# Attention whose exponentials read scores computed a second time, key-major

### What does this kernel compute?

```python
# x (8, 512, 256); adapter: hidden + relu(hidden @ w_down[b]) @ w_up[b], weights scaled by the condition
mu = jnp.mean(x, axis=-1, keepdims=True)
var = jnp.mean(jnp.square(x - mu), axis=-1, keepdims=True)
xn = (x - mu) * jax.lax.rsqrt(var + LN_EPS) * gamma + beta
qkv = jnp.einsum('bne,fe->bnf', xn, w_qkv)
q, k, v = jnp.split(qkv, 3, axis=-1)          # to_heads: (b, 16, 512, 16)
q = to_heads(q) * d ** (-0.5)
sim = jnp.einsum('bhqd,bhkd->bhqk', q, k)
sim = jnp.where(causal_mask, neg, sim)
attn = jax.nn.softmax(sim, axis=-1)
out = jnp.einsum('bhqk,bhkd->bhqd', attn, v)
x = x + out                                   # then: x = x + ffn(cond2(x))
```

### Which lines change?

The exponentials no longer read the query-major scores; these serve only for the maxima. The maxima of four heads are transposed by one matmul, split into three bf16 rows (VectorE, GpSimd) and sent by three DMAs of ScalarE's queue into three rows below the 96 query rows; the key rows have ones there. Eight heads later TensorE multiplies keys by queries with 99 rows, which gives key-major scores minus the maximum; ScalarE's exponentials write the operand of the value product directly. GpSimd sets the part above the diagonal to zero. A column of ones in the values gives the row sums. Transposes of the exponentials and VectorE's copies are gone. The projections have new places over 29 heads, the query and key buffers have three half-sequence slots, and the loop over sequences is unrolled.

```diff
-STEPS = ("MD", "MU", "DN", "UP0", "UP1", "XT0", "XT1", "QK0", "QK1", "V0", "V1", "QK2", "QK3")
-SLOTS = (("MD",), ("MU",), ("DN",), ("UP0",), ("UP1",), ("LN", "XH"), ("XT0",), ("XT1",), ("QK0",), ("QK1",),
-         ("V0",), ("V1",), ("QK2",), ("QK3",), (), ())
+PROJECT = {"MD": -13, "MU": -12, "DN": -11, "UP0": -10, "UP1": -9, "LN": -4, "XH": -4, "XT0": -3, "XT1": -1,
+           "QK0": 1, "QK1": 2, "QK2": 8, "V0": 9, "V1": 10, "QK3": 11}
+FIRST_OUT, FIRST_IN, SECOND_OUT, NEXT_ROWS = 3, 8, 12, -26 + 16
 S_UNITS = (((3, 0),), ((2, 0), (0, 384)), ((1, 0),))
 UNIT_DONE = (1, 3, 4)
 T_UNITS = (((0, 0),), ((1, 0), (3, 384)), ((2, 0),))
+HEAD_LAG = 8
...
-    qs = sb("qs", [KROWS, H, S], BF16)
-    ks = sb("ks", [KROWS, H, S], BF16)
-    COL = 32
+    qs = sb("qs", [KROWS + SHIFT, RINGS, HALF, S], BF16)
+    ks = sb("ks", [KROWS + SHIFT, RINGS, HALF, S], BF16)
     vh = [sb(f"vh{i}", [P, NQ, H, COL]) for i in range(2)]
-    nmax = sb("nmax", [P, 2, NQ])
-    probs = sb("probs", [P, 2, PACK])
+    nmax = sb("nmax", [P, 2, GH * NQ])
+    shift_p = sb("shift_p", [GH * NQ, 2, SHIFT, P], BF16)
+    shift_r = sb("shift_r", [GH * NQ, 2, P])
     probs_t = sb("probs_t", [P, 2, GH, PACK])
...
+    STEPS = range(min(PROJECT.values()) - H, HEADS + LAG + GH)
+    at_step = {s: [] for s in STEPS}
+    for n in range(B):
+        for name, lead in PROJECT.items():
+            at_step[H * (n - 1) + lead].append((n, name))
+    def shift_of(s):
+        q, left = divmod(s - GH - 1, GH)
+        return q if left == 0 and 0 <= q < HEADS // GH else None
+    def weighed(s):
+        g, left = divmod(s - LAG - GH, GH)
+        return g if left == 0 and 0 <= g < HEADS // GH else None
...
+                since(sp, t_full, 3 * (first - RINGS * HALF + HALF))
                 sp.wait_ge(stack_out[half], 16 * (n + 1))
-            def half_in(half):
-                hh = slice(half * HALF, (half + 1) * HALF)
+                slot = ring(first)
                 q_d, k_d = k.stack_d[half, 0], k.stack_d[half, 1]
+                for row, a in enumerate(Q_PARTS):
+                    sp.dma_start(qs[row * HD:(row + 1) * HD, slot, :, :], q_d[a].rearrange("(d h) s -> d h s", d=HD)
+                                 ).then_inc(stack_in[half], 16)
...
+            def shift_split(q):
+                pool.wait_ge(proj_free, proj(q, "SH") + 1)
+                g.tensor_copy(shift_p[:, q % 2, 1, :], shift_r[:, q % 2, :]).then_inc(shift_second, 1)
+                pool.wait_ge(shift_second, q + 1)
+                g.tensor_tensor(shift_p[:, q % 2, 2, :], shift_r[:, q % 2, :], shift_p[:, q % 2, 1, :], ALU.subtract
+                                ).then_inc(shift_done, 1)
+            def clear_future(g):
+                tile = probs_t[:, g // GH % 2, g % GH, :]
+                pool.wait_ge(exp_done, 3 * (g + 1))
+                first = tile[:, 0:2 * S].rearrange("p (u n) -> p u n", u=2)[:, :, 0:P]
+                g_ = nc.gpsimd
+                first = bass.AP(first.tensor, first.offset, [first.ap[0], (S, 3), (1, P)])
+                g_.affine_select(out=first, in_=first, compare_op=ALU.is_ge, fill=0.0, base=0,
+                                 pattern=[[0, 3], [1, P]], channel_multiplier=-1).then_inc(future_cleared, 1)
+                last = tile[:, S + (S - P):2 * S]
+                g_.affine_select(out=last, in_=last, compare_op=ALU.is_ge, fill=0.0, base=0,
+                                 pattern=[[1, P]], channel_multiplier=-1).then_inc(future_cleared, 1)
...
+            def scores(g):
+                i, h = divmod(g, H)
                 if h % HALF == 0:
-                    pe.wait_ge(stack_in[h // HALF], 96 * (i + 1))
+                    pe.wait_ge(stack_in[h // HALF], STACK * (i + 1))
                 for u, unit in enumerate(S_UNITS):
-                    since(pe, exp_done, 4 * (g - 1) + UNIT_DONE[u])
+                    since(pe, max_ready, 4 * (g - 1) + UNIT_DONE[u])
                     for qt, at in unit:
                         nc.tensor.matmul(s_b[u][:, at:at + (qt + 1) * P],
-                                         qs[:, h, qt * P:(qt + 1) * P], ks[:, h, 0:(qt + 1) * P],
+                                         qs[0:KROWS, ring(g), g % HALF, qt * P:(qt + 1) * P],
+                                         ks[0:KROWS, ring(g), g % HALF, 0:(qt + 1) * P],
                                          start=True, stop=False)
                         last = nc.tensor.matmul(s_b[u][:, at + qt * P:at + (qt + 1) * P], ident_b[:], causal[:],
                                                 start=False, stop=True)
                     last.then_inc(s_full, 1)
-            def turn(g, slot):
-                pe.wait_ge(exp_done, 4 * (g + 1))
+            def scores_by_key(g):
+                if g % GH == 0:
+                    q = g // GH
+                    pe.wait_ge(shift_in[q % 2], 16 * SHIFT * (q // 2 + 1))
                 for u, unit in enumerate(T_UNITS):
-                    since(pe, turned_out, 3 * (g - 1) + u + 1)
+                    since(pe, exp_done, 3 * (g - 1) + u + 1)
                     for kt, at in unit:
-                        for qt in range(kt, NQ):
-                            first = P_AT[qt] + kt * P
-                            last = nc.tensor.transpose(t_b[u][:, at + (qt - kt) * P:at + (qt - kt + 1) * P],
-                                                       probs[:, slot, first:first + P], ident[:])
+                        last = nc.tensor.matmul(t_b[u][:, at:at + S - kt * P],
+                                                ks[:, ring(g), g % HALF, kt * P:(kt + 1) * P],
+                                                qs[:, ring(g), g % HALF, kt * P:S], start=True, stop=True)
                     last.then_inc(t_full, 1)
-            def weigh_group(b, gp, par):
-                group = b * (H // GH) + gp
+            def shift_turn(q):
+                since(pe, proj_free, proj(q, "SH"))
+                pe.wait_ge(max_ready, 4 * GH * (q + 1))
+                nc.tensor.matmul(proj_b[0:GH * NQ, 0:P], nmax[:, q % 2, :], ident[:], start=True, stop=True
+                                 ).then_inc(proj_full, 1)
+            def weigh_group(group):
+                b, gp = divmod(group, H // GH)
                 if gp == 0:
-                    pe.wait_ge(proj_free, NPROJ * (b + 1))
-                pe.wait_ge(turned_out, 3 * GH * (group + 1))
+                    pe.wait_ge(proj_free, proj(b, "V1") + 1)
+                pe.wait_ge(exp_done, 3 * GH * (group + 1))
+                pe.wait_ge(future_cleared, 2 * GH * (group + 1))
...
-                    last = nc.tensor.matmul(o_b[:, qt, :], ot[:, qt * P:(qt + 1) * P],
-                                            fold[:].rearrange("p h d -> p (h d)"), start=True, stop=True)
+                    last = nc.tensor.transpose(ot_b[:, qt * P:(qt + 1) * P], ot[:, qt * P:(qt + 1) * P], ident[:])
...
+            for s in STEPS:
+                if 0 <= s < HEADS:
+                    scores(s)
+                if 0 <= s - LAG < HEADS:
+                    scores_by_key(s - LAG)
+                if weighed(s - 1) is not None:
+                    fold_group(weighed(s - 1))
+                for n, name in at_step[s]:
+                    project(n, name)
+                if shift_of(s) is not None:
+                    shift_turn(shift_of(s))
+                if weighed(s) is not None:
+                    weigh_group(weighed(s))
...
-            def exponentials(g, h):
-                for u, unit in enumerate(S_UNITS):
-                    act.wait_ge(max_ready, 4 * g + UNIT_DONE[u])
-                    since(act, t_full, 3 * (g - 1))
-                    for qt, at in unit:
-                        n = (qt + 1) * P
-                        nc.scalar.activation(probs[:, h % 2, UNIT_AT[u] + at:UNIT_AT[u] + at + n],
-                                             s_b[u][:, at:at + n], ACT.Exp,
-                                             bias=nmax[:, h % 2, qt:qt + 1],
-                                             accum_out=rsum[:, (h // GH) % 2, qt, h % GH:h % GH + 1]
-                                             ).then_inc(exp_done, 1)
-            def project(n, name, npar):
+            def exponentials(g):
+                group = g // GH
+                if g % GH == 0:
+                    since(act, pv_done, group - 1)
+                for u in range(3):
+                    act.wait_ge(t_full, 3 * g + u + 1)
+                    m = min(S, PACK - u * S)
+                    nc.scalar.activation(probs_t[:, group % 2, g % GH, u * S:u * S + m], t_b[u][:, 0:m], ACT.Exp
+                                         ).then_inc(exp_done, 1)
...
+            def shift_rows(q):
+                act.wait_ge(shift_done, q + 1)
+                g = q * GH
+                for a in range(SHIFT):
+                    act.dma_start(qs[KROWS + a:KROWS + a + 1, ring(g), g % HALF:g % HALF + GH, :],
+                                  shift_p[:, q % 2, a, :]).then_inc(shift_in[q % 2], 16)
```

(219 more changed lines are left out.)

55 lines of the change are left out of this document (11 added, 44 removed).

### What did one profiled run look like?

One profiled execution on the slowest core, in us unless ns is written; L12 is line 12 of the kernel. 1 busy time (PEld: TensorE's weight loads), 2 busy tenths in 40 slices (PEclk: granted clock), 3 DMA queues, 4 the chain that ended last, 5 costly groups with the idle time before them and its releaser, 6 DMA issues. The chain is left out here.

```text
span 1037.2 us, 19260 instructions
## 1 busy us (share of the span) xinstructions
PE 822.1 (79%) x5724; PEld 581.3 (56%) x5724; DVE 699.4 (67%) x1515; ACT 519.5 (50%) x1574; POOL 307.2 (30%) x361
## 2 busy tenths in 40 slices
PE   4558988889889889789889777769688179999930
PEld 1235656656556657456566545434377168888830
DVE  3148868788778888788788887363677046666645
ACT  1136645656456556556556564353466046666610
POOL 2301311212212212212212100373677714444420
PEclk9969989999989999999889999986889679999975
DMA  7240430430430432412403640703000023333259
GB/s 230 70 119 15 117 88 1 122 99 31 109 84 32 109 80 58 127 39 70 129 22 78 150 125 1 233 10 114 31 25 25 27 60 94 90 95 92 91 181 340
DMA packets 78118, 93.76 MB, mean 90 GB/s; under 512 B 34815, under 2 KB 66728, under 8 KB 74810
## 3 DMA queue, kind: packets, MB, share of 16 engines
q1 hardware_dynamic: 68282, 76.68, 27.2%
q0 software_dynamic: 5504, 11.54, 3.1%
q10 hardware_dynamic: 4224, 4.19, 1.2%
HBM read 61.73 MB, written 30.67 MB: 89 GB/s over the span
## 5 line engine op out<-in xcount | busy, mean ns | idle before, releaser
L579 ACT ACTIVATE probs<-s_b,nmax 128x512 f32<-128x512 f32 (+3 forms) x512 | 263.2, 526 | 241.0 <-PE t_b L476 146.5
L652 DVE TENSOR_REDUCE nmax<-s_b 128x1 f32<-128x512 f32 (+3 forms) x512 | 216.9, 483 | 83.8 <-PE s_b L464 81.7
L661 DVE COPY probs_t<-t_b 128x512 f32<-128x512 f32 (+1 forms) x384 | 206.6, 593 | 1.3 <-PE t_b L476 0.6
L461 PE MATMUL s_b<-ks,qs 96*128 96x512 bf16 (+3 forms) x512 | 136.4, 319 | 84.0 <-ACT probs L579 42.5
L476 PE MATMUL t_b<-ident,probs 128*128 128x128 f32 x1280 | 176.1, 289 | 1.5 <-DVE probs_t L661 1.5
L1353 PE MATMUL ebank<-ew_hi,split 128*128 (+1 forms) x624 | 151.6, 306 | 12.3 <-DVE x L1527 6.4
L476 PEld LDWEIGHTS t_b<-ident,probs 128*128 128x128 f32 x1280 | 150.8, 150 | 4.2 <-ACT probs L579 1.4
L461 PEld LDWEIGHTS s_b<-ks,qs 96*128 96x128 bf16 x512 | 51.2, 100 | 165.6 <-ACT probs L579 90.8
L1353 PEld LDWEIGHTS ebank<-ew_hi,split 128*128 128x128 f32 (+1 forms) x624 | 108.3, 192 | 29.8 <-issue 19.9
L579 ACT ACTIVATION_READ_ACCUMULATOR probs<-s_b,nmax 128x1 f32 x512 | 103.9, 203 | 0.0
L464 PE MATMUL s_b<-causal,ident_b 128*128 128x128 bf16 x512 | 101.8, 229 | 0.0
(11 more groups left out here) (185 smaller groups left out, 1211.2 us busy)
## 6 DMA issues: line engine op xcount, KB each, us to landing
stack_d<-arena SPq DMA_DIRECT2D x16, 768.0 KB, 5.9
arena<-yr_d SPq DMA_DIRECT2D x16, 512.0 KB, 10.2
arena<-in_w_dram SPq DMA_DIRECT2D x9, 704.0 KB, 4.4
qs<-stack_d SPq DMA_DIRECT2D x16, 384.0 KB
ks<-stack_d SPq DMA_DIRECT2D x16, 384.0 KB
arena<-disp_d SPq DMA_DIRECT2D x36, 128.0 KB, 2.6
arena<-in_x_t_dram SPq DMA_DIRECT2D x8, 512.0 KB, 3.5
qs<-stack_d SPq DMA_DIRECT2D x16, 256.0 KB
```

The costliest lines, as they stand in the source:

```text
L461: nc.tensor.matmul(s_b[u][:, at:at + (qt + 1) * P], qs[:, h, qt * P:(qt + 1) * P], ks[:, h, 0:(qt + 1) * P], start=True, stop=False)
L579: nc.scalar.activation(probs[:, h % 2, UNIT_AT[u] + at:UNIT_AT[u] + at + n], s_b[u][:, at:at + n], ACT.Exp, bias=nmax[:, h % 2, qt:qt + 1] ...
L652: v.tensor_reduce(nmax[:, slot, qt:qt + 1], s_b[u][:, at:at + (qt + 1) * P], AX_X, ALU.max, negate=True).then_inc(max_ready, 1)
L661: v.tensor_copy(probs_t[:, (h // GH) % 2, h % GH, u * S:u * S + n], t_b[u][:, 0:n]).then_inc(turned_out, 1)
```

### How fast was the old version?

| what | us |
|---|---|
| median of 3 runs | 1039.74 |
| the profiled execution, its own time | 1038.97 |
| its span | 1037.2 |
| TensorE busy in the span | 822.1 |
| VectorE | 699.4 |
| ScalarE | 519.5 |
| GpSimd | 307.2 |

### What happened to the run time?

The edit cost 3.0% of the run time.

The changed kernel takes 1070.49 us (median of 4 runs, 1069.81 to 1075.73) against 1039.8 us for the kernel before: ratio 1.030, 95% interval 1.0263 to 1.0338. It is 3% slower, where 944 us was forecast. The profiled execution took 1075.73 us.

The account below looks back on a forecast made before the run. TensorE was to set the period: 3.6 us of work plus 0.15 of waits, 3.75 us a head against 4.62. Over 128 heads that saves 111 us; 1040 - 111 + 15 gives about 944 us, between 905 and 990.

Parts of the forecast that it names:

- TensorE need about 3.6 us a head: Attention: 4.09 us busy, less 1.39 for ten transposes, plus about 0.9 for four key-major matmuls.
- the allowance for waits: Steady attention: most waits should go, as maxima free score banks and key-major work lags eight heads; 0.15 us a head left.
- its strongest way to the other side: Attention: maxima chain blocks ScalarE's or TensorE's queue 4 us in 32 groups; 128 us back, near 1060 us; slower: 0.05.
- late loads of the score rows: Attention, within the way to the other side: unrolled loads of the score rows come late, counted in its 128 us.
- the longer lag: End of attention: some eight added thin steps; with less work found in a sequence's first half, 15 us taken back.
- the forecast range: Whole kernel: between 905 and 990 us around the predicted 944 us.
- the forecast's sum: Whole kernel: about 1040 - 111 + 15 = 944 us, the 111 saved over 128 heads at 3.75 instead of 4.62 us.

### Why was the prediction wrong?

The main cause of the slower time is that ScalarE's in-order queue was made to wait, once in four heads, for the split of the maxima, ahead of exponentials that were already due. The profile shows ScalarE idle for 127.8 us in 31 such places, 4.1 us each, and for some 80 us of that the scores of the next exponentials were already there (an estimate from the timeline). With only the three small DMAs that sit behind this wait moved to SyncE's queue the kernel took 1001.52 us and not 1070.49, which is 3.8% faster than before the change. With them left on ScalarE's queue but behind the exponentials and projections of their step it took 1014.7 us. So the fault is chiefly the place of the wait, worth 56 of the 69 us, and not the price of the issues, nor the second computation of the scores.

Point by point:

- The prediction had transposes and copies go, and TensorE need about 3.6 us a head. Between the first scores and the last of a run of 128 heads it was busy 443.8 us, 3.49 us a head (443.8 / 127). That is near, but in part by luck: the granted clock was 0.88, where the forecast started from a stretch at 0.95. With the small DMAs on SyncE's queue it was 3.25 us at a clock of 0.93, so the work itself was put too high.
- The step that failed was the allowance for waits, 0.15 us a head, with the belief that most waits should go. TensorE was idle 121.8 us in that stretch, 0.96 us a head, more than the 68.9 us before. The period came out at 4.45 us (565.6 / 127) where 3.75 was forecast and 4.53 was the period before. The sum added up the busy time of each engine and did not walk through the queues in order: ScalarE's rows ahead of its exponentials, GpSimd's clearings behind 2.2 us of a projection's split, a one-column copy behind both.
- The prediction named this wait as its strongest way to the other side: a block of 4 us in each of 32 groups, and late loads of the score rows, 128 us in all. Its mechanism is what happened, and the stops were 4.1 us each; but only some 80 of their 128 us held up work, and moving the DMAs gave back 69. The late loads did not happen: none of TensorE's waits listed from 120 us on ended on them, where the kernel before had 14.0 us of such waits. Its end "near 1060 us" is also not its own sum, 944 + 128 = 1072 us. It was given a chance of 0.05.
- For the other engines the forecast was 2.2 us a head on VectorE, 2.5 on ScalarE and 2.1 on GpSimd. Measured were 2.28, 1.70 (and 0.45 of issues) and 1.67. So GpSimd had less work than forecast (one select of 384 columns takes 0.52 us and one of 128 takes 0.29), but it was done at the wrong moment. Leaving out the clearing gave 1035.82 us, some 33 us less. Two waits of TensorE had ended on GpSimd, 23.4 us for the clearing, which went with it, and 21.1 us for the copy, of which 17.5 stayed.
- Waits were paid for twice. After 1.21 and 4.22 us of idle TensorE the granted clock was 0.50 of full speed, which is 1.2 GHz, from 398 to 401 us, where it had been 1.00 from 384 to 392, and the 512-column score matmul took 0.63 us and not 0.38. Over attention the clock was 0.88 where it had been 0.94. Of the 70.9 us between first and last scores that the move to SyncE's queue gave back, 39.9 were idle time and 31.0 were less busy time for the same matmuls, at a clock of 0.93. By the ratio of the two clocks alone it would be 24 us (an estimate, 443.8 x (1 - 0.88 / 0.93)).
- For the longer lag 15 us were taken back, and the start and the end of attention were 45.2 us longer, so this term was too small by 30 us. At the start 12.8 us stand as TensorE's wait for a memset of ones: 12288 columns on 3 partitions took VectorE 10.30 us, and the first matmul began at 18.7 us and not at 5.9. The projections of the second sequence now stand ahead of the first scores in the queues: the first half of the queries and keys left for DRAM at 50.1 us and their loads were issued by 58.5, and the scores still began at 88.2, right behind a projection's matmuls. That second part was read from the trace and not tried alone. Waiting for the memset only ahead of its first use gave 1067.46 us, no gain that the runs resolve, with the first scores 7.5 us earlier. The end of attention grew from 14.6 to 34.4 us. It was still 31.0 with the DMAs on SyncE's queue, 29.0 with the late wait for the memset and no clearing besides, and 26.9 with the maxima's rows left out altogether. The lag of eight heads is the likely reason for most of it; no run changed the lag.

With the DMAs on SyncE's queue, the memset awaited only ahead of its first use and the clearing left out, the kernel took 956.05 us, 114 us less than the changed kernel and inside the forecast range. That does not make the forecast's sum right. This kernel leaves out the clearing, without which the part above the diagonal is weighed too, and two errors met in it: TensorE was busy 3.12 us a head and not 3.6, and idle 0.48 us a head and not 0.15, which gave a period of 3.60 us at a clock of 0.97. The fastest kernel measured that still clears the part above the diagonal and has the maxima's rows took 1001.52 us, outside the range.

Two statements of the Trainium skill bear on this. "VectorE: DVE Perf Modes", section "Zero memsets can be issued as uint32 (trn2)", says that a memset takes one cycle per element whatever the type. The rows agree as to the type: 12288 columns of bf16 took 10.30 us, 0.84 ns each, and 2048 columns of f32 took 1.76 us, 0.86 ns each. They do not agree with a cycle at the 0.96 GHz that the page's specifications give, which would be 1.04 ns; the measured time decides. "DMA: Bandwidth & Descriptors", section "Issuing engines are not separate DMA queues", says that starting DMAs from several engines saves only the time on the sequencer that it takes to start them. The rows agree that the DMAs got no faster: they landed in 1.7 us (median) from either queue. But here the time of issue was the smaller part of what the move saved: 56 of the 69 us came back with the issues still on ScalarE, only behind the work that was due.

Left open: the chain of the maxima's rows as a whole is worth some 118 us (952.1 us with it left out), of which the move of the DMAs gave back 69. Of the other 49 us, 43.0 lie between the first scores and the last, 25.0 of them idle time of TensorE and 18.0 its busy time, at the same clock of 0.93, and 4.1 at the end of attention. The idle part fits TensorE's turn of the maxima, which waits up to 1.4 us for the projection just ahead of it in the one shared bank, 22 us in all; no run changed that alone.

### What carries over to other kernels?

When a change moves a small chain onto a queue that also feeds the busiest engine, write down for each in-order queue what stands behind each new wait and when it is due; sums of busy time can't show it. Put the wait behind the work that is already due, or on a queue with nothing urgent. A prologue's memset is priced by its columns, not by its bytes or partitions (two memsets show it here). Its wait belongs at the first use; here that brought the first scores forward by 7.5 us, and no gain in time that the runs resolve.

### What did the runs show that was not expected?

- Three DMA issues take 1.79 us of ScalarE's sequencer, but when exponentials have been handed over ahead of them, these run on during the issues. What is left is the tail: in 26 of 32 groups the next exponential began 0.05 us after the third issue, and the kernel stayed 13 us above the one that issues from SyncE's queue.
- Moving the small DMAs off ScalarE's queue saved nearly as much in TensorE's busy time (31.0 us, clock 0.88 to 0.93) as in its idle time (39.9 us).
- A memset of three partitions cost 10.30 us, and one of 128 partitions with a sixth of the columns 1.76 us.
